# Another order for the turned squares, the joins and the norms between two stages of a graph network

## The diff under test

The six held squares are turned in three pairs (row 4, 3, 2), each pair right behind the pull of its row, no longer between the products of brought-down squares. Their fourth PSUM bank is `pe_flip` in place of `pe_turn[0]`. On VectorE the joins of quarters 2 and 1 come ahead of the norm of quarter 3, and the join of quarter 0 ahead of two additions. The brought-down sums go round four banks throughout; before, only the first four did, and the rest alternated between two. The projections of the quarters stand one pull earlier.

```diff
-    seq += column_pulls(0)[:3] + belows(6) + column_pulls(0)[3:] + belows(5) + belows(4)
+    seq += column_pulls(0)[:4] + belows(6) + column_pulls(0)[4:]
...
-SWAPS = [(k, r) for k in (1, 0) for r in range(2, HELD_TO)]
+SWAPS = [(k, r) for r in range(HELD_TO - 1, 1, -1) for k in (1, 0)]
...
-            return (pe_near, pe_turn[2], pe_far, pe_more)[n if n < FIRST_BELOWS else n % 2]
+            return (pe_near, pe_turn[2], pe_far, pe_more)[n % BELOW_BANKS]
...
-            return (pe_far, pe_more, pe_turn[1], pe_turn[0])[b]
+            return (pe_far, pe_more, pe_turn[1], pe_flip)[b]
...
-                if n >= FIRST_BELOWS:
-                    need(pe, brought_taken, n - 1)
+                if n == 2:
+                    pe.wait_ge(swapped_back, PB * len(SWAPS))
+                need(pe, brought_taken, n - BELOW_BANKS + 1)
...
+            def swap(r):
+
+                for n in [n for n, square in enumerate(SWAPS) if square[1] == r]:
+                    k = SWAPS[n][0]
+                    for b in range(PB):
+                        if n:
+                            pe.wait_ge(swapped_back, PB * (n - 1) + b + 1)
+                        elif b < 2:
+                            pe.wait_ge(sent_taken, len(SENT))
+                        elif b == 2:
+                            pe.wait_ge(column_taken, 2)
+                        else:
+                            pe.wait_ge(flip_taken, FLIP_NO["x1", ROW_ORDER[HOP2][-1]] + 1)
+                        for m in range(PB):
+                            ins = pe.transpose(swap_bank(b)[:, m * P:(m + 1) * P],
+                                               lying((COLUMN, r, k), m)[:, b * P:(b + 1) * P], ident[:, :])
+                        ins.then_inc(swapped, 1)
...
-            pull_column(column_pulls(0)[:2])
+            pull_column(column_pulls(0)[:1])
             pulled_rows(3)
+            pull_column(column_pulls(0)[1:2])
+            pulled_rows(2)
             pull_column(column_pulls(0)[2:3])
-            pulled_rows(2)
+            swap(4)
+            pull_column(column_pulls(0)[3:4])
+            pulled_rows(1)
             below_rows(6)
-            pull_column(column_pulls(0)[3:])
-            pulled_rows(1)
+            swap(3)
+            pull_column(column_pulls(0)[4:])
+            swap(2)
             below_rows(5)
             below_rows(4)
             pulled_rows(0)
-            swap(0)
-            below_rows(3, (1, 2))
-            below_rows(2, (3, 4, 5))
+            below_rows(3)
+            below_rows(2)
             below_rows(1)
             below_rows(0)
...
-            for c in (2, 1, 0):
-                take_column(c)
-
+            take_column(2)
+            take_column(1)
             for n, (k, r) in enumerate(SWAPS):
+                if (k, r) == (1, 2):
+                    take_column(0)
                 act.wait_ge(swapped, PB * (n + 1))
...
-            norm_pulled(3)
             join_pulled(2)
             join_pulled(1)
+            norm_pulled(3)
             norm_pulled(2)
+            norm_pulled(1)
             add_below(6)
-            norm_pulled(1)
+            join_pulled(0)
             add_below(5)
             add_below(4)
-            join_pulled(0)
             norm_pulled(0)
```

More of the change, by code:

```diff
@@ L169, in sequence @@
     seq += column_pulls(1) + pulls(ROW_ORDER[HOP2][-1])
-    seq += column_pulls(0)[:3] + belows(6) + column_pulls(0)[3:] + belows(5) + belows(4)
-    seq += belows(3) + belows(2) + belows(1) + belows(0)
+    seq += column_pulls(0)[:4] + belows(6) + column_pulls(0)[4:]
+    for k in range(PANELS - 3, -1, -1):
+        seq += belows(k)
     return seq + squares(CHEB1) + squares(CHEB2) + CHEB3_LIST
@@ L357 @@
 BROUGHT_NO = {s: n for n, s in enumerate(BROUGHT)}
-FIRST_BELOWS = len(belows(6) + belows(5) + belows(4))
+BELOW_BANKS = 4
 LAST_OF = {}
@@ L988, in pulled_rows, with below_rows @@
                     project(P, [(pulled_sums[:, c, :], wb[:, W_GCN, :])])
-            def below_rows(k, swaps=()):
+            def below_rows(k):
                 pe.wait_ge(y2_ready, Y2_ORDER.index(k // 2) + 1)
-                for at, item in enumerate(belows(k)):
+                for item in belows(k):
                     multiply_below(item)
[L995 to L1011, removed]
+            def swap(r):
[14 more added lines that the diff above has]
+                        ins.then_inc(swapped, 1)
             pull_column(column_pulls(2))
```

## The computation

```python
x = layernorm(x + L0(x, adj))     # two hops: x = tanh([adj @ x, x] @ W[k])
# L1: deg = adj.sum(0) + 1; dinv = rsqrt(deg); z = dinv * (x @ W)
#     out = relu(dinv * (adj.T @ z + z) + b)
x = layernorm(x + L1(x, adj))     # its result is called y2 in the kernel
# L2: t0 = x, t1 = adj @ x, t2 = 2 adj @ t1 - t0, t3 = 2 adj @ t2 - t1
x = layernorm(x + L2(x, adj))     # sum over k of t_k @ weight[k]
x = layernorm(x + L3(x, adj))     # attention, in which adj is the mask
```

## Baseline

| | before |
|---|---|
| time, median of three runs | 1024.78 us |
| the profiled execution: its own time / its span | 1024.88 us / 1023.1 us |
| TensorE matmuls busy | 916.9 us (90%) |
| VectorE busy | 458.5 us (45%) |
| ScalarE busy | 257.0 us (25%) |
| mean granted TensorE clock | 0.963 of full speed |
| read from and written to HBM | 358 GB/s over the span |
| chain that ended last | PE 79%, DMA 8%, DVE 5%, POOL 3%, issue 3% |

### Profiler output for the unedited kernel

How to read it: one execution, slowest core, us unless ns; L and a number is a source line. 1 busy time by engine, 2 the same in 40 slices (tenths; PEclk the granted TensorE clock), 3 DMA queues, 4 the chain that set the end, 5 groups by cost and what they waited for, 6 DMA issues and landing times.

```text
span 1023.1 us, 11806 instructions
## 1 busy us (share of the span) xinstructions
PE 916.9 (90%) x4306; PEld 461.1 (45%) x4306; DVE 458.5 (45%) x1194; ACT 257.0 (25%) x701; POOL 74.6 (7%) x88
## 2 busy tenths in 40 slices
PE   5799999999999999999888899999999999999600
PEld 3456666666664444435333443444444444434300
DVE  6686677566543324152306713432124211355545
ACT  3466657556443122213000130000000000000000
POOL 4000000000000000000000000121102200000173
PEclk9899999999999999999998999999999999999955
DMA  9999999999987999999999989999979998996012
GB/s 294 398 414 418 421 419 423 422 423 421 423 354 287 351 419 406 415 414 416 416 409 416 414 352 403 421 422 391 336 289 370 361 359 313 367 422 261 19 36 45
DMA packets 81550, 367.24 MB, mean 359 GB/s; under 512 B 19216, under 2 KB 19280, under 8 KB 53712
## 3 DMA queue, kind: packets, MB, share of 16 engines
q1 hardware_dynamic: 68304, 289.43, 71.6%
q10 hardware_dynamic: 9216, 67.11, 15.7%
q0 software_dynamic: 3968, 9.90, 3.3%
HBM read 297.21 MB, written 69.21 MB: 358 GB/s over the span
## 4 chain that ended last, share of the span: by engine, by line
PE 79%; DMA 8%; DVE 5%; POOL 3%; issue 3%; SPq 1%; ACT 0%; POOLq 0%; DVEq 0%; ACTq 0%
PE pe_far L841 28%; PE pe_near L844 17%; PE pe_turn L813 10%; DMA arena<-in_adj_dram 6%; PE pe_rows L932 4%; PE pe_far L844 3%; POOL vectors L786 3%; PE pe_more L813 3%; PE pe_more L890 2%; PE pe_far L890 2%; PE pe_near L868 2%; PE pe_turn L868 2%; PE pe_turn L908 1%; DMA arena<-turned_scratch 1%; PE pe_flip L925 1%
## 5 line engine op out<-in xcount | busy, mean ns | idle before, releaser
L841 PE MATMUL pe_far<-arena,vectors 128*128 128x512 f32 x672 | 295.7, 593 | 0.6 <-DVE vectors L1641 0.5
L844 PE MATMUL pe_near<-arena,vectors 128*64 128x512 f32 x848 | 203.7, 605 | 6.7 <-ACT half_sums L1212 3.1
L841 PEld LDWEIGHTS pe_far<-arena,vectors 128*128 128x128 f32 x672 | 124.4, 190 | 142.5 <-issue 141.4
L1183 ACT ACTIVATE arena<-pe_turn 128x512 f32<-128x512 f32 x240 | 137.1, 595 | 157.6 <-PE pe_turn L813 156.3
L1387 DVE MAX8 top<-arena 128x8 f32<-128x512 f32 x256 | 158.3, 681 | 33.2 <-DMA arena<-in_adj_dram 31.7
L813 PE MATMUL pe_turn<-ident,arena 128*128 128x128 f32 x960 | 123.8, 280 | 17.6 <-DMA arena<-in_adj_dram 11.5
L813 PEld LDWEIGHTS pe_turn<-ident,arena 128*128 128x128 f32 x960 | 108.9, 143 | 59.0 <-issue 44.2
L844 PEld LDWEIGHTS pe_near<-arena,vectors 128*64 128x64 f32 x848 | 54.9, 137 | 103.6 <-issue 74.8
L776 POOL DMA_INDIRECT pulled_sums<-in_adj_dram,cut_no_u x32 | 30.6, 955 | 780.9 <-DVE vectors L1379 564.5
L1628 DVE TENSOR_TENSOR sums<-pe_far,sums 64x512 f32<-64x512 f32 x14 | 9.6, 683 | 150.0 <-PE pe_far L841 150.0
L890 PE MATMUL pe_far<-arena,vectors 128*64 128x512 f32 x192 | 45.3, 594 | 0.6 <-DVE vectors L1497 0.6
(11 more groups left out here) (186 smaller groups left out, 691.6 us busy)
## 6 DMA issues: line engine op xcount, KB each, us to landing
arena<-turned_scratch SPq DMA_DIRECT2D x153, 1024.0 KB, 9.2
arena<-in_adj_dram SPq DMA_DIRECT2D x120, 1024.0 KB, 18.5
turned_scratch<-arena ACTq DMA_DIRECT2D x64, 1024.0 KB, 8.2
vectors<-in_x_dram SPq DMA_DIRECT2D x8, 128.0 KB, 12.2
feats_scratch<-below SPq DMA_DIRECT2D x8, 128.0 KB, 4.3
out_dram<-shared SPq DMA_DIRECT2D x4, 256.0 KB, 2.6
pulled_sums<-in_adj_dram,cut_no_u POOLq DMA_INDIRECT x32, 7.2
vectors<-feats_scratch,neighbour_u POOLq DMA_INDIRECT x32, 2.5
```

The costliest lines, as they stand in the source:

```text
L841: ins = pe.matmul(bank[:, :], vectors[:, k * PB + b, slot:slot + 2, :].rearrange("p a f -> p (a f)"), tile, start=(first and b == 0), stop ...
L844: ins = pe.matmul(bank[side(b), :], vectors[:, k * PB + b, slot, :], tile, start=(first and b < 2), stop=(last and b >= 2))
L1183: act.activation(tile_of(square)[:, b, :], turn_bank(use)[:, :], ACT.Copy, accum_out=total if square[0] == HOP1 else None).then_inc(evacua ...
```

## Forecast, written ahead of the run

TensorE was taken to set the end where the change acts: 7.7 us of waits and 4.5 us of clock go, 3.6 us comes in, net 8.6 us. 1024.8 - 8.6 = about 1016 us, range 1012.5 to 1021.

## Timing with the edit

Faster: a run takes 0.84% less time than it did.

| | before | after |
|---|---|---|
| time, median of four runs each | 1023.90 us | 1015.68 us (1015.56 to 1016.12) |
| ratio of after to before | | 0.9916, 95% interval 0.9904 to 0.9929 |
| profiled execution: its own time / its span | 1024.88 / 1023.1 us | 1015.79 / 1013.9 us |
| TensorE matmuls busy | 916.9 us | 917.3 us |
| VectorE busy | 458.5 us | 458.6 us |

The work is the same; what changed is when it is done. The medians differ by 8.2 us, and the ratio puts the gain at 0.84%. It took 97.36 us before and 87.20 us after, 10.16 us less.

A forecast was written before the change was run, and what follows sets the result against it.

The forecast's parts named there:

- Waits for joins: TensorE's two waits for VectorE's joins of pulled sums, 4.75 and 2.95 us, should go: 7.7 us gained.
- Lost clock: Slow TensorE work behind both waits, 2.6 us, and a granted clock of 0.94 from 575 to 606 us, 1.9: 4.5 gained.
- Turned pairs: Second square of each of three pairs waits for ScalarE's copies back: 1.2 us a pair, 3.6 us added.
- Does the gain last: DMA engines are full and earlier work eats the loads' lead; turned squares need no load, lead expected to suffice, barely.
- The strongest counter-case of the prediction: Lead gone: join waits become equal load waits, clock falls again, 3.6 us of paired turns on top: 1028 us; no separate chance.

## Review

### Why the prediction was right

**The main cause.** The forecast was about 1016 us, from 12.2 us removed and 3.6 us added; the kernel took 1015.68 us, 0.9916 of before. The main cause of the gain: between the second and third layers TensorE no longer waits 7.7 us for VectorE's joins, and no longer loses 4.2 us to the half clock behind these waits. VectorE joined the pulled sums only after a norm that the join does not need. With the joins alone put back behind the norms in the changed kernel, the projections again waited 4.73 and 1.48 us and the kernel took 1021.94 us, 6 us more. But the joins alone, in the kernel before, gave only some 5 us (1019.36 us, 0.9949). The rest needs TensorE's new order. The time from the first pull of column 0 to the start of the third layer, in the profiled executions, shows the steps: 97.36 us before, 93.18 with the joins first, 90.75 with the projections also one pull earlier, 88.57 with the squares also turned in pairs between the pulls, 87.20 with four banks as well. By the medians of the whole kernel the joins alone (1019.36 us) and the whole change (1015.68 us) are told apart, neighbouring steps between them are not.

**Waits for joins: 7.7 us, right.** Both went (4.75 and 2.95 us), and no wait for a norm took their place. That this needs both halves was in the prediction as one clause ("the joins now come first, and pulls, turned squares and products stand between each norm and what needs it"), and the runs bear it out. With the joins alone, TensorE waited 2.99 us for the norm itself and 1.69 us at the first turned square.

**Lost clock: 4.5 us, nearly right.** Between the same events at either clock, the stretch from the second quarter's projection to the next pull took 5.44 us before (549.73 to 555.17) and 2.95 after (552.34 to 555.29, up to the turned squares; the same work), and that from the last projection to the end of the first turned square took 4.47 us, against 2.73 in the kernel with filled waits. That is 2.49 + 1.74 = 4.2 us. The idling is behind it: with both waits filled by matmuls that nobody reads, the projections came no earlier, yet the clock was 1.00 and the eight matmuls took 1.94 us in place of 3.63. Of two such kernels one moved the median by 0.28%, 2.9 us, and the other by 0.13%, which is not clear of noise, so how much an average execution gets back is less sure. The Trainium skill, in "TensorE: Matmul & The Clock Gate", section "What's actually happening", says that the throttled state is the default and that activity releases it; the trace agrees, with a granted clock of 0.50 from 549.7 to 555 us, right behind the wait of 4.75 us, and of 1.00 again from 556 to 557 us.

**Turned pairs: 3.6 us, too much.** I took 1.2 us for each pair, as the price of turning two squares with nothing between them. A pair took 4.71 us where two single turned squares take 2 x 1.90 = 3.80 (583.02 to 584.92 before), so 0.91 us a pair and 2.7 us in all. ScalarE's first copy frees its bank 0.69 us after TensorE has stopped, as I had it. What I had too high is the pace of the rest: the copies start 0.47 to 0.49 us apart, and TensorE fills a bank in 0.44 us when nothing holds it up, so each of the other three banks costs only some 0.05 us.

**Waits for loads: not in the sum, 1.1 us gained.** The pulls of column 0 waited 1.46 + 0.36 us before and 0.42 + 0.32 after, because a second projection now stands between them and fills the time until the load has landed. The sum is then 7.7 + 4.2 + 1.1 - 2.7 = 10.3 us, and the traces give 10.16 for this part.

**Does the gain last: right, but I undervalued the move.** I priced turning the squares between the pulls as a cost and only added that it gives back some of the lead of the loads. It is what keeps the loads from setting the pace. With the squares turned one by one where they were, with two banks, and the rest of TensorE's and VectorE's order as in the changed kernel, two pulls of 3.65 us started 5.11 us apart, TensorE waited 1.45, 0.99 and 1.40 us for loads, and the kernel took 1019.13 us, 3.5 us more than with all of the change. Of this the traces give 2.2 us to the move and 1.4 us to the four banks, which the medians do not separate. The strongest counter-case of the prediction, waits for joins that become waits for loads and lose the clock again, had 1028 us, 12 us above the forecast. Its waits for loads are real, but only without the move, for a smaller price, and with no lost clock behind them.

**Four banks: not priced.** With two banks the third product behind the last projection waited 1.69 us for the last norm. This is a cost that the change avoids, and no part of the sum above.

**What the sum left out.** The part around the change gained 10.2 us and the program reached it 0.9 us earlier (over all traces it is reached between 529.5 and 531.8 us, so this is chance), yet the span shrank by 9.2 us: 1.8 us went elsewhere, in the last layers, as the last section shows. So 8.6 us is close partly by luck. The overpriced pairs (0.9 us) and the unpriced loads (1.1 us) made it too small, the clock (0.3 us) and the last layers too large. The starting point moves as well: the forecast counted from 1024.78 us, the median before is 1023.90 us with the fourth run, so the kernel after lies 8.2 us below the median before, and 9.1 us below the number that the forecast began with.

### What to carry to other kernels

When an engine works its list in order, put what another engine waits for ahead of what it does not need, and then check what the waiting engine reads next: with the joins first the wait moved to the norm, and only work between the two removed it. Where loads set the pace for a while, put work there that needs no load, even if it costs some stalls of its own: turning the squares in pairs cost 2.7 us, and by the traces that part of the kernel was still 2.2 us shorter with it. The medians alone do not show this step. Count an idle stretch of TensorE with the slow matmuls behind it, here 4.2 us for 7.7 us of waits, but see whether the loads can follow when that time comes back: with the waits merely filled, 3.1 to 3.3 us of it was left.

### What the runs showed of the hardware

The clock also fell in the last layers, in some executions and not in others. In the kernel after, the windows from 902 us on:

```profile
902.00:909.00 7.00, 4.83 (x28) 2.18 (x26) 5.17 (x20) 0.59 (x1) 0.00 (x0) 0.98 1.01 420
908.00:908.50 0.50, 0.50 (x4) 0.21 (x6) 0.47 (x2) 0.00 (x0) 0.00 (x0) 1.00 0.99 410
909.00:914.00 5.00, 5.00 (x18) 1.30 (x16) 4.08 (x16) 0.73 (x2) 0.00 (x0) 0.68 1.01 418
```

The timelines of TensorE at this same place, of before, of after and of after with two banks:

```profile
917.91 1.08 PE L932 MATMUL pe_rows<-stack,sums 128*128 128x64 f32 x8 [2.17 <-issue]
918.91 3.65 PE L844 MATMUL pe_near<-arena,vectors 128*64 128x512 f32 x16
```

```profile
906.87 1.08 PE L934 MATMUL pe_rows<-stack,sums 128*128 128x64 f32 x8 [2.17 <-issue]
907.87 5.35 PE L845 MATMUL pe_near<-arena,vectors 128*64 128x512 f32 x16
```

```profile
909.16 1.08 PE L935 MATMUL pe_rows<-stack,sums 128*128 128x64 f32 x8 [2.17 <-issue]
910.17 5.35 PE L845 MATMUL pe_near<-arena,vectors 128*64 128x512 f32 x16
```

All eight traced kernels idle 2.16 or 2.17 us here and then do the same work. In six of them the matmuls take 3.65 us, in these two 5.35. In the kernel after the clock fell only after 908.50 us, when TensorE had been at work again for 1.6 us. That the idle stretch brings the fall is likely, but no run here tests it, nor what decides between the two outcomes. These 1.7 us are about what the last layers took back; with one trace of the kernel after, whether all its executions lose them is not shown.

The three waits of 0.69 us among the turned pairs did not lose the clock in any of the three traces that have them, and in the kernel after, from 544.04 to 548.70 us, with transposes only and one such wait, it stayed at 1.00. Idle stretches of 1.69 us kept it in both cases seen (the joins first alone, two banks), while those of 2.95 and 2.99 us were followed by a fall.
